# Shared experts of all four blocks in the first block, the bias of a chunk in quarters of the array, the target row added on GpSimd, five weight buffers, another order in the last block

## The chip, the cores and the metric

One core of a Trainium2 chip runs the kernel. The metric is the device time of one execution in microseconds (us), taken as the median of several runs. The engines are named as in the profile: PE (TensorE matmul), PEld (its weight load), DVE (VectorE), ACT (ScalarE), POOL (GpSimd) and SP (SyncE, which issues most DMAs).

## The reference, cut to what matters

Two layers over 2048 tokens (8 sequences of 256) of 128 features. Layer 0 is a small state space model beside a gated feed-forward net. Layer 1 is a test-time-training attention (16 heads of 64, chunks of 64 tokens) beside a mixture of 8 experts (2 per token) with one shared expert:

```
xn = layernorm(x);  x = x + L0_attn(xn) + L0_ffn(xn)
xn = layernorm(x);  x = x + L1_attn(xn) + L1_moe(xn)

# L0_attn, its short part
xp = h @ xp_w.T + xp_b;  a = exp(-exp(xp[..., :16]));  b = silu(xp[..., 16:]) * sum(h)

# L1_attn: for each head, chunk after chunk, W and b carried on
Z1 = xk @ W + b;  x_hat = (Z1 - mean) / std
grad_output = gamma * x_hat + beta - (xv - xk)
gxh = grad_output * gamma
grad_x = (64 * gxh - sum(gxh) - x_hat * sum(gxh * x_hat)) / (64 * std)
W = W - (eta * xk).T @ grad_x;   b = b - sum(eta * grad_x)
Zq = xq @ W + b;  out = xq + gamma * (Zq - mean) / std + beta;   y = out @ wo

# L1_moe
routed = sum over the 2 best experts e of share_e * (gelu(xf @ w1[e] + b1[e]) @ w2[e] + b2[e])
shared = (gelu(xf @ sw1 + sb1) @ sw2 + sb2) * 0.1
```

## The kernel before, in words

Features lie on partitions and tokens in the free dimension, in four blocks `i` of 512 tokens. Layer 0 runs first for all blocks (0 to 226 us of the trace). Layer 1 then runs block after block, each in four chunks `c` of 64 positions of two sequences, so 16 chunks of a recurrence. Every engine has a program written out by hand, and semaphores join them; nothing reorders the work. PSUM has 8 banks of 512 columns: banks 0 and 1 hold `Z1`, 2 and 3 hold `Zq`, bank 7 sums the output of a block, and banks 4 to 6 are a ring of three that all other products take in the order of the list `ring`.

One chunk goes like this. `keys_through` makes `Z1` with 32 matmuls of 64x64, on top of a bias that `key_bias` has put in the bank (a matmul of a -1 block matrix `M_NEG` with the running sum `esum`, whose 128 rows it adds up within each half). ACT squares it, DVE and POOL make the deviation (`key_variances`, a power on POOL), and DVE goes through `gradients`: `normal`, `scaled`, `shifted`, `by_normal`, `summed`, `along`, `less_along`, `less_mean`, `stepped`, `totalled`, each in two halves `p` of 8 heads (even and odd heads, "by parity"). `stepped` releases `updates` on PE (32 matmuls of 64x64 into two ring banks), from which DVE's `weights` make the new W, and the next `keys_through` follows. In `to_next` PE runs `key_bias` for half 0, `updates`, `key_bias` for half 1, `keys_through`. The query side lags behind: `queries_through` (with its own bias, line 901), squares, `query_variances`, `query_deviations` on POOL, `normalise_queries` on DVE, then `turn_queries` (transposes) on PE, and at last `project_rest` into bank 7.

The tokens' target `xv - xk` comes from `project_targets`: three matmuls in fp32r (a high and a low half) and a fourth with 33 rows (`both` and `shift`, line 805) that adds gamma times beta. The shared expert is `shared_up` (12 fp32r matmuls per block) and, in `project_out`, a matmul with `wqo` and four with `sw2`.

The experts' work is cut into 39 tiles of 128 token slots. GpSimd scatters the tokens to DRAM by expert during block 0 (`scatter_rows`, 32 indirect DMAs) and gathers the results during block 3 (`gather_rows`, 32 more). A step of `tiles` runs `tile_down(k - 2)` and `tile_up(k)`; `STEPS` says how many steps stand in which chunk (5 in chunk 3 of block 0, then 4, 2, 6, 5, 5, 2, 6, 5, 1). Each tile needs 512 KB of weights in one of three buffers `wtile`, which SP loads by `weights_in(k)` once the tile three before has been used:

```
def weights_in(k):
    if k >= 3:
        sp.wait_ge(r_pe, ring_no["y", k - 3, 0] + 1)
```

## Time and profile before

| | us |
|---|---|
| median of 3 runs | 779.86 (771.16 to 780.84) |
| the profiled execution | 780.24 |
| its span, first to last instruction | 778.1 |
| mean granted TensorE clock in it | 0.917 of 2.4 GHz |

The profile is of one execution. The span is what the rows below divide up; 2.1 us lie around it. A float32 matmul stands in the trace as two records and an fp32r matmul as one. Ends of matmuls are modelled, so the step from start to start is what one costs in a stream, and the mean duration is not.

### The profile page before, as it was taken

How to read it: one execution, taken by the hardware profiler on the slowest of the kernel's cores; microseconds unless marked ns; L12 is line 12 of the kernel's file. 1: busy time of each engine (PE TensorE's matmuls, PEld its weight loads, DVE VectorE, ACT ScalarE, POOL GpSimd, SP SyncE). 2: the span in 40 equal slices, each digit the busy share in tenths (PEclk: the TensorE clock that was granted, in tenths of full speed). 3: DMA queues.
4: the chain of work that ended last, by engine and by line, in shares of the span. 5: the costliest groups of instructions: out<-in, count | busy, mean ns of one | idle time of the engine just before them, and what ended most of it. 6: DMA issues, size and time to landing. Idle time of an engine off the chain costs nothing.

```text
span 778.1 us, 13167 instructions
## 1 busy us (share of the span) xinstructions
PE 678.8 (87%) x5295; PEld 440.4 (57%) x5295; DVE 413.1 (53%) x833; ACT 306.5 (39%) x607; POOL 232.6 (30%) x174
## 2 busy tenths in 40 slices
PE   4999999999999196889899888988997889898776
PEld 2445443434546174477656767765676666565565
DVE  0612604525223877885564918272674648848562
ACT  1353255343355132155324634542454353144313
POOL 1291000010002578841030323101130311658471
PEclk9998999999989688699899977988999999998978
DMA  7900000000000010241411333132114220001010
GB/s 284 366 1 13 2 0 13 1 0 14 0 14 1 21 36 32 82 149 56 136 42 41 96 96 110 63 101 83 33 60 130 66 68 16 16 28 34 23 41 28
DMA packets 34431, 46.64 MB, mean 60 GB/s; under 512 B 3371, under 2 KB 19395, under 8 KB 33988
## 3 DMA queue, kind: packets, MB, share of 16 engines
q1 hardware_dynamic: 32324, 41.61, 16.3%
q0 software_dynamic: 2048, 4.20, 1.8%
q8 instruction: 42, 0.69, 0.3%
q14 instruction: 17, 0.14, 0.1%
HBM read 36.30 MB, written 9.50 MB: 59 GB/s over the span
## 4 chain that ended last, share of the span: by engine, by line
PE 76%; DVE 10%; ACT 4%; POOL 4%; issue 3%; DMA 2%; SPq 0%; ACTq 0%; DVEq 0%; POOLq 0%
PE ps L787 10%; PE ps L727 7%; PE ps L739 7%; PE ps L874 6%; PE ps L840 5%; PE ps L883 4%; PE ps L848 4%; PE ps L914 4%; PE ps L933 3%; PE ps L901 3%; PE ps L812 3%; POOL xs_dram L606 2%; PE ps L716 2%; PE ps L928 2%; PE ps L717 2%
## 5 line engine op out<-in xcount | busy, mean ns | idle before, releaser
L593 POOL TENSOR_TENSOR small<-small 128x8 f32<-128x8 f32 x32 | 52.7, 1661 | 205.3 <-DVE small L1492 205.3
L636 POOL TENSOR_TENSOR small<-small 128x8 f32<-128x8 f32 x32 | 52.0, 1642 | 64.9 <-DVE small L1484 64.9
L549 POOL TENSOR_TENSOR small<-small 128x4 f32<-128x4 f32 x8 | 8.7, 1093 | 198.3 <-DVE small L1316 198.3
L874 PEld LDWEIGHTS ps<-wst,work 64*64 64x64 f32 x1792 | 52.6, 141 | 25.1 <-issue 17.9
L840 PE MATMUL ps<-xgT,wtile 128*128 128x128 f32 x312 | 46.2, 296 | 21.4 <-issue 12.8
L1193 ACT ACTIVATE work<-ps,b1t 128x128 f32<-128x128 f32 x156 | 44.6, 368 | 47.5 <-PE ps L840 47.5
L1166 ACT ACTIVATE sq<-ps 128x512 f32<-128x512 f32 x32 | 19.2, 600 | 97.9 <-PE ps L874 97.6
L874 PE MATMUL ps<-wst,work 64*64 64x64 f32 x1792 | 56.5, 228 | 0.3 <-DVE wst L1516 0.3
L727 PE MATMUL ps<-work,l 128*128 128x512 f32 x128 | 56.6, 595 | 0.0
L739 PE MATMUL ps<-work,l 128*128 128x512 f32 x128 | 56.2, 593 | 0.0
L840 PEld LDWEIGHTS ps<-xgT,wtile 128*128 128x128 f32 x312 | 41.6, 207 | 24.0 <-issue 20.9
L606 POOL DMA_INDIRECT xs_dram<-wtile,pos x32 | 44.7, 1397 | 16.8 <-issue 16.8
L883 PE MATMUL ps<-l,mats 128*128 128x512 f32 x48 | 32.5, 766 | 19.5 <-DVE l L1566 19.5
L848 PE MATMUL ps<-wtile,work 128*128 128x128 f32 x312 | 46.9, 298 | 0.0
L1483 DVE TENSOR_REDUCE small<-sq 128x8 f32<-128x512 f32 x32 | 21.8, 681 | 47.2 <-ACT sq L1166 47.2
L848 PEld LDWEIGHTS ps<-wtile,work 128*128 128x128 f32 x312 | 42.6, 209 | 2.5 <-issue 1.4
L1516 DVE TENSOR_TENSOR wst<-wst,ps 128x512 f32<-128x512 f32 x24 | 16.4, 688 | 50.3 <-PE ps L914 49.6
L617 POOL DMA_INDIRECT got<-ys_dram,pos x32 | 40.3, 1260 | 9.4 <-issue 9.4
L739 PEld LDWEIGHTS ps<-work,l 128*128 128x128 f32 x128 | 24.2, 190 | 30.1 <-issue 30.1
L914 PEld LDWEIGHTS ps<-l 64*64 64x64 f32 x1024 | 32.6, 151 | 14.0 <-issue 8.5
L812 PE MATMUL ps<-mats,sq 128*128 128x128 f32 x128 | 20.8, 315 | 22.4 <-DVE sq L1498 22.4
L727 PEld LDWEIGHTS ps<-work,l 128*128 128x128 f32 x128 | 24.0, 190 | 28.7 <-issue 28.7
(220 smaller groups left out, 1334.4 us busy)
## 6 DMA issues: line engine op xcount, KB each, us to landing
wtile<-in_mw SPq DMA_DIRECT2D x78, 256.0 KB, 3.0
xs_dram<-ybuf SPq DMA_DIRECT2D x1, 2560.0 KB, 19.7
xg<-xs_dram SPq DMA_DIRECT2D x10, 256.0 KB, 3.7
ys_dram<-ybuf SPq DMA_DIRECT2D x10, 256.0 KB, 3.7
l<-in_h SPq DMA_DIRECT2D x2, 1024.0 KB, 7.3
x_sb<-in_xT SPq DMA_DIRECT2D x4, 256.0 KB, 4.7
x_dram<-x_sb SPq DMA_DIRECT2D x4, 256.0 KB, 2.4
acc<-x_dram SPq DMA_DIRECT2D x1, 1024.0 KB, 4.9
```

Of the source, the lines that this page charges most:

```text
L593: pool.tensor_tensor(small[:, 240 + 8 * p:248 + 8 * p], small[:, 224 + 8 * p:232 + 8 * p], small[:, 384:392], ALU.pow).then_inc(q_r.sem, 1)
L606: pool.indirect_dma_start(xs_dram, bass.IndirectOffsetOnAxis(ap=pos[:, s * NT + j:s * NT + j + 1], axis=0), xtok[:, j, :], None).then_inc( ...
L636: pool.tensor_tensor(small[:, 16 + 8 * p:24 + 8 * p], small[:, 8 * p:8 * p + 8], small[:, 384:392], ALU.pow).then_inc(z_r.sem, 1)
L727: mm = pe.matmul(to[m], h1[:, k, m * P:(m + 1) * P], u0[:, k], start=(k == 0), stop=(k == KC - 1), skip_group_check=True)
L739: mm = pe.matmul(to[m], h2[:, k, m * P:(m + 1) * P], g1[:, k], start=(k == 0), stop=(k == KC - 1), skip_group_check=True)
L787: mm = pe.matmul(to, left(l), right(r), start=(n == 0), stop=(closed and n == 2))
L840: mm = pe.matmul(to[:, f * P:(f + 1) * P], wtile[:, k % 3, 0, f * P:(f + 1) * P], xgT[:, n % 2, t * P:(t + 1) * P], start=True, stop=True)
L848: mm = pe.matmul(to[:, 0:P], hidt[:, k % 2, f], wtile[:, k % 3, 1, f * P:(f + 1) * P], start=(f == 0), stop=(f == KC - 1))
L874: mm = pe.matmul(ps[64 * b:64 * b + 64, at:at + HD], x[r, q, fr:fr + CH], w(r, b, q), start=False, stop=True, skip_group_check=True)
L883: pe.matmul(bank(p), mat(M_NEG), by_parity(esum if c else e_init, p), start=True, stop=False, skip_group_check=True)
L914: mm = pe.matmul(to[b][64 * p:64 * p + 64, q * HD:(q + 1) * HD], ktok[r, nat], eg[r, nat], start=True, stop=True, skip_group_check=True)
L1193: ins = act.activation(hidt[:, k % 2, f], src[:, f * P:(f + 1) * P], ACT.Gelu, bias=b1t[:, k * KC + f:k * KC + f + 1])
```

## The change

- `weights_in(k)` has five buffers (`WBUF`): two more lie in `got`, the buffer of the gathered rows, which is used in block 3 alone. It waits for tile k - 5.
- `shared_up` and the new `shared_down` run for all four blocks in block 0: blocks 0 and 1 in chunk 0, block 2 in chunk 1, block 3 in chunks 1 and 2. `shared_up` is one float32 matmul per bank in place of three fp32r. The sum of a block is copied to `got` by ACT (`shared_in`) and added to `acc` by DVE (`add_shared`); `project_out` keeps only its matmul with `mb2`.
- The bias of a chunk is put in by four matmuls of 64 rows and 64 columns of the array (`bias`) in place of two with the full array; for the odd heads the halves of `esum` are stored crossed, so that the four use the four different quarters. `key_bias` stands as a whole behind `updates`, and the query's bias (`query_bias`) ahead of `turn_queries`.
- The target row (`gb`, gamma times beta) is added by GpSimd in `shift_targets`, two additions of 128x512 per chunk; the 33-row matmuls go. `wt`, `gg`, `gb`, `e_init`, `esum` and `eg` are stored by parity, so that half `p` is one run of 512 columns; their loads are cut into pieces of 256 bytes.
- The bias `xp_b` of layer 0 comes in through ACT instead of through a one-row matmul.
- Places change: `project_out` and `project_rest` come earlier or in two parts, in block 3 the gathered rows stand behind other work, and `normalise_queries(3, 2)` stands ahead of `add_routed` and `weights` on DVE.

```diff
+        WBUF = 5
+        def shared(i):
+            return got[:, i // 2].rearrange("p k d -> p (k d)")[:, i % 2 * NB:(i % 2 + 1) * NB]
+        def wbuf(k):
+            n = k % WBUF
+            return wtile[:, n] if n < 3 else got[:, n - 1].rearrange("p (a k) d -> p a (k d)", a=2)
...
             def weights_in(k):
-                if k >= 3:
-                    sp.wait_ge(r_pe, ring_no["y", k - 3, 0] + 1)
+                if k >= WBUF:
+                    sp.wait_ge(r_pe, ring_no["y", k - WBUF, 0] + 1)
...
+            def shift_targets(i, c):
+                for p in range(2):
+                    t = ttok[:, c % 2, p * QD:(p + 1) * QD]
+                    pool.wait_ge(r_act, taken_no["t", i, (c, p)])
+                    pool.tensor_tensor(t, t, gb[:, p * QD:(p + 1) * QD], ALU.add).then_inc(z_tt.sem, 1)
...
                     rows(i, c)
+                    if c + 1 < NCH:
+                        shift_targets(i, c + 1)
+                    elif i + 1 < NBLK:
+                        shift_targets(i + 1, 0)
...
                 for k in range(DC):
-                    pe.matmul(to, xp_w[:, k], hs[:, k], start=(k == 0), stop=False)
-                pe.matmul(to, xp_b, ones, start=False, stop=True).then_inc(a_xp.sem, 1)
+                    mm = pe.matmul(to, xp_w[:, k], hs[:, k], start=(k == 0), stop=(k == DC - 1))
+                mm.then_inc(a_xp.sem, 1)
...
-                    pe.matmul(to, both[:, :], by_parity(shift, p), start=False, stop=True).then_inc(r_pe, 1)
...
+            def shared_down(i):
+                if i:
+                    pe.wait_ge(s_in, i)
+                pe.wait_ge(r_act, taken_no["su", i, KC - 1])
+                pe.wait_ge(ld_m, 16)
+                pe.matmul(bank(7), wqo[:, :], xn[:, i * NB:(i + 1) * NB], start=True, stop=False, skip_group_check=True)
                 for f in range(KC):
-                    product(free("su", i, f), lambda s: sw1[:, s, f * P:(f + 1) * P],
-                            lambda s: xb_s[:, s]).then_inc(r_pe, 1)
+                    mm = pe.matmul(bank(7), sw2[:, f], hid[:, f], start=False, stop=(f == KC - 1),
+                                   skip_group_check=True)
+                mm.then_inc(s_out, 1)
...
+            def bias(to, sums):
+                for p in range(2):
+                    for b in range(BPB):
+                        a = 1 - b if p else b
+                        pe.matmul(ps[64 * b:64 * b + 64, (to + p) * NB:(to + p + 1) * NB],
+                                  mats[64 * a:64 * a + 64, M_NEG * P + 64 * a:M_NEG * P + 64 * a + 64],
+                                  sums[64 * a:64 * a + 64, p * QD:(p + 1) * QD], start=True, stop=False,
+                                  skip_group_check=True).then_inc(z_bias, 1)
+                biased[to] += 1
...
             def to_next(i, c):
-                key_bias(i, c + 1, 0)
                 updates(i, c)
                 if i == 0 and c == 0:
                     shares_turned()
-                key_bias(i, c + 1, 1)
+                key_bias(i, c + 1)
                 keys_through(i, c + 1)
...
                 turn_keys(i, 2)
-                if i:
-                    shared_up(i)
+                if i == 0:
+                    shared_up(3)
                 tiles(steps_of(i, 2, 0, 1))
+                query_bias(i, 1)
                 turn_queries(i, 0)
                 queries_through(i, 1)
...
-                act.activation(ssm[0:NST, 0], xp[0:NST], ACT.Exp).then_inc(a_ex.sem, 1)
-                act.activation(ssm[0:NST, 1], xp[32:32 + NST], ACT.Copy).then_inc(a_ex.sem, 1)
+                act.activation(ssm[0:NST, 1], xp[32:32 + NST], ACT.Identity, bias=xp_b[32:32 + NST]).then_inc(a_ex.sem, 1)
+                act.activation(ssm[0:NST, 0], xp[0:NST], ACT.Exp, bias=xp_b[0:NST]).then_inc(a_ex.sem, 1)
...
+                    if p == 0:
+                        tt(esum[:, ev], past_sum[:, ev], eg[:, ev], ALU.add).then_inc(z_es.sem, 1)
+                    else:
+                        tt(half_of(esum, 0), half_of(past_sum, 0), half_of(eg, 1), ALU.add)
+                        tt(half_of(esum, 1), half_of(past_sum, 1), half_of(eg, 0), ALU.add).then_inc(z_es.sem, 1)
```

How the order changes is seen at three places. On PE, in chunk 0 of block 0 and at the start of chunk 1, the program before has the shared expert of block 0 (names `xb_s,sw`), the ranks of the routing (`sq,acc`), then bias half, `updates` (64x64 from `l`), bias half, `keys_through` (`wst,work`), `turn_keys`, the query projection (`xb_s,wq`) and the query's bias:

```order
L787 MATMUL ps<-xb_s,sw 128x512 x12
L958 MATMUL ps<-sq,acc 128x128
L959 MATMUL ps<-acc 128x128
L960 MATMUL ps<-sq,acc 128x8
L883 MATMUL ps<-l,mats 128x512
L914 MATMUL ps<-l 64x64 x32
L965 MATMUL ps<-mats,sq 128x128
L883 MATMUL ps<-l,mats 128x512
L874 MATMUL ps<-wst,work 64x64 x32
L812 MATMUL ps<-mats,work 128x128 x8
L787 MATMUL ps<-xb_s,wq 128x512 x24
L901 MATMUL ps<-l,mats 128x512 x2
```

In the changed program the same place reads as follows, from behind the ranks on (`xn,sw` is `shared_up`, `xn,wqo` and `work,sw` are `shared_down`):

```order
L853 MATMUL ps<-xn,sw 128x512 x4
L861 MATMUL ps<-xn,wqo 128x512
L863 MATMUL ps<-work,sw 128x512 x4
L853 MATMUL ps<-xn,sw 128x512 x2
L861 MATMUL ps<-xn,wqo 128x512
L863 MATMUL ps<-work,sw 128x512 x4
L967 MATMUL ps<-l 64x64 x32
L1015 MATMUL ps<-mats,sq 128x128
L925 MATMUL ps<-l,mats 64x512 x4
L917 MATMUL ps<-wst,work 64x64 x32
L840 MATMUL ps<-mats,work 128x128 x8
L925 MATMUL ps<-l,mats 64x512 x4
```

The shared work of two blocks fills the place ahead of `updates`, the bias is one group of four behind it, and the query's bias has moved ahead of the query projection. On POOL, from chunk 0 of block 0 on, the program before alternates the powers (`small<-small`, line 636 for keys, 593 for queries) with the scatters:

```order
L636 TENSOR_TENSOR small<-small 128x8 x2
L606 DMA xs_dram<-wtile,pos 5120x128 x12
L636 TENSOR_TENSOR small<-small 128x8 x2
L606 DMA xs_dram<-wtile,pos 5120x128 x12
L593 TENSOR_TENSOR small<-small 128x8 x2
L636 TENSOR_TENSOR small<-small 128x8 x2
```

and the changed program has two additions to the targets (`x_sb<-x_sb,gb`) behind each group of scatters:

```order
L660 TENSOR_TENSOR small<-small 128x8 x2
L628 DMA xs_dram<-wtile,pos 5120x128 x12
L610 TENSOR_TENSOR x_sb<-x_sb,gb 128x512 x2
L660 TENSOR_TENSOR small<-small 128x8 x2
L628 DMA xs_dram<-wtile,pos 5120x128 x12
L610 TENSOR_TENSOR x_sb<-x_sb,gb 128x512 x2
L615 TENSOR_TENSOR small<-small 128x8 x2
L660 TENSOR_TENSOR small<-small 128x8 x2
```

So the powers stand one pair of additions later in the queue. On ACT, in layer 0, the functions on `xp` of a block before:

```order
L1119 ACT_TABLE_LOAD
L1119 ACTIVATE work<-ps 16x512
L1120 ACTIVATE work<-ps 16x512
L1121 ACTIVATE work<-ps 16x512
L1122 ACTIVATE work<-ps 16x512
```

and after:

```order
L1182 ACTIVATE work<-ps,small 16x512
L1183 ACT_TABLE_LOAD
L1183 ACTIVATE work<-ps,small 16x512
L1184 ACTIVATE work<-ps 16x512
L1186 ACTIVATE work<-work 16x512
```

The table load has moved behind the first of them, which waits for `xp`.

## Rows read from the trace of the kernel before

**Rows 1.** The page: busy us, share of the span and instructions of each engine.
```profile
PE 678.8 (87%) x5295; PEld 440.4 (57%) x5295; DVE 413.1 (53%) x833; ACT 306.5 (39%) x607; POOL 232.6 (30%) x174
```

**Rows 2.** Stretches: us; busy PE, PEld, DVE, ACT, POOL; granted clock; DMA share; GB/s.
```profile
246.00:332.00 86.00, 58.60 (x697) 40.16 (x696) 67.70 (x150) 23.33 (x39) 62.79 (x44) 0.78 0.12 39
332.00:360.00 28.00, 25.46 (x243) 19.73 (x241) 18.24 (x36) 16.61 (x38) 6.94 (x5) 0.94 0.40 123
360.00:643.50 283.50, 254.45 (x2563) 192.64 (x2561) 158.28 (x301) 123.90 (x303) 55.67 (x36) 0.92 0.25 79
643.50:748.20 104.70, 91.45 (x962) 61.26 (x961) 79.06 (x151) 33.75 (x67) 59.60 (x41) 0.93 0.08 21
```

**Rows 3.** PE's groups: busy us, mean ns of one, then idle us before and releaser.
```profile
L840 PE MATMUL ps<-xgT,wtile 128*128 128x128 f32 x312 | 46.2, 296 | 21.4 <-issue 12.8 <-DMA wtile<-in_mw 6.5 <-ACT ybuf L1201 1.5
```

**Rows 4.** Timeline, SP and PE, chunk 1 of block 1: start, us, what, idle before.
```profile
441.86 0.38 SPq L497 DMA_DIRECT2D wtile<-in_mw  x1
...
444.88 0.79 PE L840 MATMUL ps<-xgT,wtile 128*128 128x128 f32 x5 [2.42 <-issue]
```

**Rows 5.** Timeline of PE at the end of block 0: keys, targets, two biases.
```profile
345.75 5.86 PE L787 MATMUL ps<-xb_s,wk 128*128 128x512 f32 x24
351.45 1.05 PE L848 MATMUL ps<-wtile,work 128*128 128x128 f32 x8
...
353.59 0.95 PE L787 MATMUL ps<-wt,xb_s 128*128 128x512 f32 x3
...
354.89 0.97 PE L787 MATMUL ps<-wt,xb_s 128*128 128x512 f32 x3
...
356.21 1.98 PE L883 MATMUL ps<-e_init,mats 128*128 128x512 f32 x4
358.12 1.91 PE L874 MATMUL ps<-w_init,work 64*64 64x64 f32 x64
```

**Rows 6.** Line 874 alone in windows of 0.02 us: how many are in flight.
```profile
358.70:358.72 0.02, 0.02 (x8) 0.02 (x6) 1.00 0.00 0
359.02:359.04 0.02, 0.02 (x12) 0.02 (x8) 1.00 0.00 0
```

**Rows 7.** Waits in total: us, times, longest.
```profile
PE ps L812 <- DVE sq L1498: 22.4, 12, 5.7
...
PE ps L883 <- DVE l L1566: 19.5, 3, 15.1
```

**Rows 8.** Timeline of PE in the last chunk of block 3.
```profile
724.73 1.91 PE L914 MATMUL ps<-l 64*64 64x64 f32 x64
...
727.62 1.91 PE L874 MATMUL ps<-wst,work 64*64 64x64 f32 x64
...
732.38 1.09 PE L812 MATMUL ps<-mats,sq 128*128 128x128 f32 x8 [1.82 <-DVE sq L1498]
...
748.23 1.03 PE L914 MATMUL ps<-l 64*64 64x64 f32 x28 [0.96 <-DVE l L1560]
```

**Rows 9.** Timeline of layer 0: one group of DVE, beside POOL's work and without it.
```profile
167.13 2.21 DVE L1321 TENSOR_SCALAR got<-mats,small 128x128 f32<-128x128 f32 x4 [1.12 <-POOL small L549]
167.74 1.32 POOL L587 TENSOR_TENSOR xb_s<-xn,xb_s 128x512 fp32r<-128x512 f32 x1
...
237.72 0.88 DVE L1321 TENSOR_SCALAR got<-mats,small 128x128 f32<-128x128 f32 x4 [1.12 <-POOL small L549]
```

**Rows 10.** Timeline of POOL in chunk 1 of block 0: power, scatters, powers.
```profile
281.86 3.51 POOL L636 TENSOR_TENSOR small<-small 128x8 f32<-128x8 f32 x2 [2.71 <-DVE small L1484]
...
305.14 3.28 POOL L593 TENSOR_TENSOR small<-small 128x8 f32<-128x8 f32 x2
308.40 3.23 POOL L636 TENSOR_TENSOR small<-small 128x8 f32<-128x8 f32 x2
```

**Rows 11.** Timeline of ACT in layer 0, block 0.
```profile
58.41 1.28 ACT L1119 ACT_TABLE_LOAD   x1
60.44 0.59 ACT L1119 ACTIVATE work<-ps 16x512 f32<-16x512 f32 x1 [0.75 <-PE ps L756]
```

234 lines of the change are left out of this document (139 added, 95 removed).

## The prediction

> **What bounds the kernel now.** Read the busy shares first [rows 1]: PE is busy for 87% of the span and DVE for 53%. Then go by stretch [rows 2], since the share is an average over different limits. In blocks 1 and 2 (360 to 643.5 us) PE is busy for 254 of 283.5 us and DVE for 158: PE is the bound, and PE time taken away there is gained as long as nothing else is late. From 246 to 332 us (chunks 0 to 2 of block 0) PE is busy for 59 of 86 us, at a mean granted clock of 0.78, while DVE has 68 and POOL 63: there the recurrence sets the pace, and PE has room. Block 3 (643.5 to 748.2) lies between, with PE 91 and DVE 79 of 105.
>
> How fast can the recurrence go once PE is out of its way? The last chunk shows it [rows 8]: from the start of `keys_through` (727.62) to that of `updates` (748.23), which waits for DVE's `stepped`, pass 20.6 us. 1.4 of these are two reductions of `query_variances` that only chunk 3 has inside. From `updates` to the next `keys_through` pass 2.9 us (724.73 to 727.62). So a chunk that DVE sets takes about 20.6 - 1.4 + 2.9 = 22.1 us, while blocks 1 and 2 take 283.5 / 8 = 35.4. There is much to win in between.
>
> **Weight buffers.** `tile_up` has idle time of 21.4 us ahead of it [rows 3]. Part of it is called "issue", but the timeline shows it to be weights: the second load of a tile is issued at 441.86 and PE starts at 444.88, 3.0 us later and after 2.42 us of idle time [rows 4]. It is issued only once the tile three before has been used, one step of about 1.8 us (8 + 8 records of 128 columns) ahead of its need. With five buffers it is issued three steps ahead, 5.4 us, which covers 3.0 us and SP's own work. I take 20 us, and 10 as the lower end, should the loads of one group of steps crowd each other.
>
> **Targets.** From the first matmul of one half to that of the next pass 1.30 us (353.59 to 354.89) with the 33-row matmul in between [rows 5]. 24 fp32r matmuls take 5.70 us (345.75 to 351.45), 0.24 each, so three take 0.71. The fourth thus costs 0.59 us, more than twice a full one, as the array shape changes before and behind it. 32 of them are 19 us, 9.4 in blocks 1 and 2.
>
> **Shared expert.** A float32 matmul of 512 columns takes 1.91 / 2 = 0.95 us with a change of shape (356.21 to 358.12 for two [rows 5]), some 0.9 in a stream. Blocks 1 and 2 lose 24 fp32r (5.7 us) and 2 x 5 float32 (9.0): 14.7 us. Block 3 loses the same once more. Block 0 gets 16 + 20 of them, 32 us, less the 7 that it had. This is not free everywhere: chunk 0 has a wait of 15.1 us there [rows 7], which 15.6 - 2.8 us of new work fill; chunk 1 and 2 had about 1 + 6 and 3 us of waits, with the 4 + 4 us of the others' new work beside savings of their own. I take block 0's first three chunks as unchanged by it: PE comes to `updates` about when DVE does, and stays at the higher clock, which makes `updates` and `keys_through` shorter by up to 3 us, but POOL gives that back (below). If the cover fails, the stretch loses up to 8 us.
>
> **Bias in quarters.** The size of this term rests on whether four matmuls in four quarters of the array run side by side. The trace does show that different halves do: line 874 goes from rows 0 to 63 of the array to rows 64 to 127 in the middle, and where it does, 12 records are in flight in place of 8 [rows 6]. So a bias of four quarters should take one matmul's time, 0.9 us, in place of 1.8. The query bias (16 of them) has more in it: it moves ahead of `turn_queries`, where PE waits for DVE anyway, 22.4 us in 12 waits [rows 7] and 1.82 in [rows 8], so nearly all of its 1.8 us goes from the path: 8 x 1.8 = 14.4 us in blocks 1 and 2. Of the key bias the first half (0.95) is on the path where PE is late, ahead of `updates`; the second half hides behind DVE's `weights` between `updates` and `keys_through`, and so should the new group. That gives 6 x 0.95, and 2 x 0.9 in the first chunks of a block: 7.5 us. Bounds: with no overlap between the two matmuls of one bank, 1.8 us per bias and 20 us lost over the kernel; with better luck nothing more, as the rest is hidden.
>
> Behind the row stands a rule that speaks against this step. The Trainium skill (TensorEngine Tiling (Array Packing), Gotcha 1: PSUM Pressure) says that different row tiles cannot use the same PSUM bank at the same time; the first two quarters of `bias` are in different rows and write one bank, in different partitions. By that rule a bias takes two turns. No row here shows such a pair: line 874 changes its bank with its rows. It is a rival below.
>
> **Target row on GpSimd.** It adds 2 x 16 = 32 additions of 128x512 to POOL's queue, 1.32 us each by the nearest row (line 587 [rows 9]). Who is blocked? In layer 0 a group of four on DVE takes 2.21 us beside line 587 and 0.88 without POOL [rows 9]: DVE lost the whole of POOL's instruction. So each addition can hold a DVE instruction for 1.3 us, 2.6 us per chunk, if it falls into `gradients`. It comes after the chunk's `project_targets`, which PE reaches late where PE is the bound (no cost) and early where DVE is (full cost). A chunk that DVE sets thus takes 22.1 + 2.6 = 24.7 us. Bounds: 22.1 and 24.7; I take the upper one, since DVE has hardly any pause there. The Trainium skill (SBUF — State Buffer, Who interferes with whom) names the same: a two-input VectorE operation and a GpSimd operation that reads SBUF exclude each other for a whole instruction. The sum is the same by it.
>
> POOL's own queue: in chunk 1 of block 0 the power for keys starts at 281.86, then come 12 scatters to 305.1, the query's powers, and the next keys' power at 308.40 [rows 10], which DVE is waiting for. The two additions stand in between and make it 2.6 us later; this eats what chunk 0 gains. In block 3 chunks 1 and 2 have 12 gathers each, so a round of POOL is 3.3 + about 18 + 2.6 + 3.3 = 28 us there, more than 24.7: POOL sets these two.
>
> **Layer 0.** `xp` loses its one-row matmul (1.1 us), but the table load, which ran at 58.41 before the wait for `xp` [rows 11], now stands behind the first function. ACT waited 0.75 us for that matmul; now it waits for nothing there but loads the table 1.28 us on the path: -0.75 + 1.28 = +0.5 at most, +0.35 with the shorter sequence, x4 = +1.4 us. The targets and the first bias before 246 us give 2 back. Sum: -1.
>
> **The sum.** 332 to 360 us (28.0): one query bias 1.8, a key bias 0.9, targets 1.2, weights 0.7: -4.5. Blocks 1 and 2: 20 (weights, of which 0.7 are already used) + 9.4 + 14.7 + 14.4 + 7.5 + 3.6 (two waits of 1.8 ahead of `turn_queries` that `project_rest` now fills) = 69. The granted clock is 0.92 there [rows 2], so 16% or 45 us run at the lower level (1.2 GHz); most follows the waits for weights, and half of it is worth something: 9 us more. 283.5 - 78 = 205.5, or 25.7 per chunk, which is just above the 24.7 that DVE allows, so hardly any gain is capped. I take 206. Block 3: PE has 60 to 65 us of work left for 105, so it goes by the others: 24.5 (as now) + 28 + 28 + 19 = 99.5, -5. After 748.2: the query bias and the wait for `normalise_queries` go from the path, -4. Together -1 + 0 - 4.5 - 77.5 - 5 - 4 = -92. The profiled execution had 780.2 us (the median of the runs is 779.86, the same): **688 us**.
>
> **The rivals.** (A) The forecast, 688. (B) The two quarters of one bank take turns: a bias takes 1.8 us; against A 12 key biases lose 0.9 each, the first ones 3 x 0.9, the query's about half of 16 x 0.9: +20, 708. For it: no row shows such a pair. Against: [rows 6] show shared use of everything else. (C) DVE isn't held by POOL, since the additions fall into its waits: about eight chunks win 2.6 us, 20 in all, 668. (D) PE waits more often for DVE, and each wait lowers the clock, as in 246 to 332 us (0.78): `updates`, bias and `keys_through` together take 3 us longer at the lower level, and they are on the recurrence. In eight chunks +24, 712. (E) The side on which it is slower: the clock stays at its lower level for most of blocks 1 and 2, as small quarter matmuls and waits take the place of full ones. PE's work of some 190 us there would take 380; the change loses its gain of 92 us from the point where half of that work runs at 1.2 GHz. Against: 0.92 now, with 64x64 matmuls in plenty. All of it: 860. (F) The change doesn't do what it says for weights, as SP's queue or the DMAs are too slow: +14, 702.
>
> **How the numbers follow.** Chances: A 0.5, B 0.16, C 0.15, D 0.12, E 0.03, F 0.04. The range of 8 in 10 reaches from C with a little more (660) to D with as much (724). About 2% is what a measurement of this kernel can tell from no change. All cases but E are faster by more than that; I leave as much for no change, for what I have not seen: 0.94, 0.03, 0.03.
>
> **What the profile of the changed kernel would show.** The waits of `tile_up` for weights gone (below 3 us). Line 925 in groups of four, with the next line 0.95 to 1.1 us behind its start; 1.9 would be B, 3.6 would be all four in turn. In chunk 0 of block 0 shared work in place of the 15 us wait, with the clock at 1. From `keys_through` to `updates` 19 to 22 us in block 3; DVE instructions of 1.3 us and more above their 0.69 beside line 610 on POOL, or none (C). Between the starts of POOL's first powers in chunks 1, 2 and 3 of block 3 about 28 us. In layer 0 the same length within 2 us. I would be wrong by most if PE's clock fell, or if several small waits of PE for ACT and the ring of three banks, which I have put at nothing, add up.

## The result, and the profile after

The changed kernel takes 709.54 us (median of 10 runs, 705.49 to 713.64), against 775.04 us before on the same chips (10 runs, 771.16 to 784.39): a ratio of 0.9155 (95% interval 0.9114 to 0.9195), 8.5% faster. The forecast was 688 us with a range of 660 to 724. Its profiled execution took 706.38 us, with a span of 704.5. The two profiled executions (780.24 and 706.38) lie 73.9 us apart and the medians 65.5, since the one of before lies above its median. So the stretches below show some 8 us more gain than the medians do, and no run says in which of them these 8 us lie.

The page of the changed kernel has this row of engines (it answers to [rows 1]):

```profile
PE 622.3 (88%) x5415; PEld 414.0 (59%) x5415; DVE 437.3 (62%) x853; ACT 306.8 (44%) x611; POOL 274.0 (39%) x198
```

The shares say little. What tells where the time went is a cut at the same five places of both programs: the first `keys_through`, that of block 1, that of block 3, the last `updates`, the end. Before (columns as in [rows 2]):

```profile
0.00:245.90 245.90, 228.33 (x628) 109.31 (x628) 81.46 (x184) 100.81 (x138) 37.51 (x40) 0.97 0.16 56
245.90:358.10 112.20, 82.26 (x872) 58.14 (x871) 85.89 (x184) 39.34 (x76) 69.73 (x48) 0.82 0.19 60
358.10:641.60 283.50, 254.45 (x2561) 192.63 (x2560) 158.26 (x300) 123.90 (x303) 55.67 (x36) 0.92 0.25 79
641.60:748.20 106.60, 93.35 (x1025) 63.09 (x1025) 79.13 (x151) 34.34 (x68) 59.60 (x41) 0.94 0.08 21
748.20:778.10 29.90, 20.38 (x212) 17.20 (x212) 8.35 (x15) 8.13 (x22) 10.08 (x10) 0.77 0.14 45
```

and after:

```profile
0.00:260.10 260.10, 231.69 (x622) 112.27 (x623) 78.67 (x184) 101.22 (x138) 33.73 (x34) 0.93 0.17 53
260.10:368.90 108.80, 94.22 (x953) 61.16 (x954) 93.94 (x190) 49.53 (x92) 77.90 (x55) 0.94 0.22 72
368.90:576.80 207.90, 200.80 (x2596) 165.29 (x2597) 172.85 (x310) 115.94 (x295) 82.25 (x53) 0.98 0.33 103
576.80:679.30 102.50, 77.94 (x1032) 59.56 (x1033) 83.02 (x154) 32.07 (x64) 70.06 (x49) 0.82 0.08 22
679.30:704.50 25.20, 17.69 (x216) 15.69 (x216) 8.86 (x16) 8.03 (x22) 10.03 (x9) 0.84 0.17 53
```

| stretch | forecast | measured | difference |
|---|---|---|---|
| up to the first keys | -1 | +14.2 | +15.2 |
| block 0 | -4.5 | -3.4 | +1.1 |
| blocks 1 and 2 | -77.5 | -75.6 | +1.9 |
| block 3 | -5 | -4.1 | +0.9 |
| after the last updates | -4 | -4.7 | -0.7 |
| sum | -92 | -73.6 | +18.4 |

So the layer that the change hardly touches lost 14 us, and behind it each stretch of this pair came out within 2 us of its forecast (how much of that is luck is told further down). Against the medians the forecast gain of 92 us is 26.5 too large. In blocks 1 and 2 TensorE was busy for 200.8 us in place of 254.5 and idle for 7.1 in place of 29.1.

**Where the first stretch lost its time.** Two places. The first is the end of each block of layer 0. ACT's functions on `xp` and the output matmul (line 795) of block 1, in the changed kernel's timeline:

```profile
119.83 0.68 ACT L1182 ACTIVATE work<-ps,small 16x512 f32<-16x512 f32 x1 [1.90 <-PE ps L783]
120.53 1.28 ACT L1183 ACT_TABLE_LOAD   x1
121.82 0.68 ACT L1183 ACTIVATE work<-ps,small 16x512 f32<-16x512 f32 x1
...
126.50 1.40 PE L795 MATMUL ps<-work,xgT 16*128 16x512 f32 x2 [2.42 <-DVE work L1523]
```

and that matmul before:

```profile
124.22 1.09 PE L767 MATMUL ps<-work,xgT 16*128 16x512 f32 x2 [0.84 <-DVE work L1447]
```

The table load stands between two functions that both have their input. TensorE waits 2.42 us in place of 0.84, and the matmul takes 1.40 in place of 1.09 because its clock has fallen. Over the four blocks the waits grew from 5.2 us (the first row here) to 11.5 (the row of line 795 under **Waits**), and the last of these matmuls, that of block 3, starts at 232.73 in place of 224.74:

```profile
PE ps L767 <- DVE work L1447: 5.2, 4, 1.8
```

```profile
224.74 1.49 PE L767 MATMUL ps<-work,xgT 16*128 16x512 f32 x2 [1.77 <-DVE work L1447]
```

```profile
232.73 1.81 PE L795 MATMUL ps<-work,xgT 16*128 16x512 f32 x2 [3.35 <-DVE work L1523]
```

The second place is the layer norm of block 3, the last before the recurrence. GpSimd, DVE and TensorE there:

```profile
247.23 2.48 POOL L610 TENSOR_TENSOR x_sb<-x_sb,gb 128x512 f32<-128x512 f32 x2 [49.20 <-ACT x_sb L1300]
249.66 1.02 POOL L573 TENSOR_TENSOR small<-small 128x4 f32<-128x4 f32 x1
250.72 0.87 DVE L1397 TENSOR_SCALAR got<-mats,small 128x128 f32<-128x128 f32 x4 [6.15 <-POOL small L573]
251.65 2.08 PE L712 MATMUL ps<-got,mats 128*128 128x512 f32 x2 [4.44 <-DVE got L1397]
```

and the same matmul before:

```profile
240.21 1.13 PE L684 MATMUL ps<-got,mats 128*128 128x512 f32 x2
```

The norm's power (line 573) had its input at 244.6, but `shift_targets(0, 0)` stands ahead of it in GpSimd's queue, waiting for ACT's copy of the targets. TensorE stands still for 4.44 us, and its matmul (line 712) then takes 2.08 us for what took 1.13 before, at the clock's lower level (1.2 GHz; the mean granted clock from 247 to 262 us is 0.66). From the last matmul of layer 0 to the first keys pass 27.4 us (232.7 to 260.1) in place of 21.2 (224.7 to 245.9).

**The bias.** One group in chunk 2 of block 1, and line 925 alone in a window of 0.02 us:

```profile
450.47 1.09 PE L925 MATMUL ps<-l,mats 64*64 64x512 f32 x8 [0.40 <-DVE l L1653]
451.81 1.91 PE L917 MATMUL ps<-wst,work 64*64 64x64 f32 x64 [0.26 <-DVE wst L1598]
```

```profile
450.48:450.50 0.02, 0.02 (x4) 0.02 (x4) 1.00 1.05 410
```

All four quarters are in flight 0.02 us after the first began. The group takes 1.09 us. The next line starts 1.34 us behind the group's start, where 0.95 to 1.1 was forecast and 1.9 would be rival B: TensorE stands idle for 0.26 us, which the profile puts to DVE's `weights` here and to the group itself at 12 other places (2.9 us in all). So rival B is out. The rule that the prediction weighed, that of the Trainium skill (TensorEngine Tiling (Array Packing), Gotcha 1: PSUM Pressure), does not hold for this pair: the first two quarters are in different rows, write one bank in different partitions, and run together. The measurement decides.

**Waits of TensorE and DVE.** The largest in the changed kernel (columns as in [rows 7]); none of `tile_up` for weights is among them, where 21.4 us stood in [rows 3]:

```profile
PE ps L967 <- DVE l L1642: 22.0, 6, 8.1
PE ps L795 <- DVE work L1523: 11.5, 4, 3.4
PE ps L712 <- DVE got L1397: 6.8, 2, 4.4
```

The first are `updates` waiting for `stepped`, the recurrence. GpSimd does hold DVE where they meet, in chunk 2 of block 1:

```profile
444.39 4.45 POOL L610 TENSOR_TENSOR x_sb<-x_sb,gb 128x512 f32<-128x512 f32 x2 [9.37 <-ACT x_sb L1300]
...
446.07 1.65 DVE L1642 TENSOR_TENSOR l<-l,small 128x512 f32<-128x512 f32 x1
```

`stepped` takes 1.65 us in place of 0.69, 0.96 more where 1.3 was expected, and the two additions 4.45 in place of 2.5. And GpSimd's round in block 3, from chunk 1's key powers to chunk 2's, took 28.2 us, where 28 was forecast:

```profile
607.09 3.23 POOL L660 TENSOR_TENSOR small<-small 128x8 f32<-128x8 f32 x2 [0.68 <-DVE small L1560]
...
635.27 3.23 POOL L660 TENSOR_TENSOR small<-small 128x8 f32<-128x8 f32 x2
```

The sum of block 3 hides two errors, though. From keys to keys its chunks take 26.7, 28.0 and 24.2 us, and the last one 23.6 to its `updates`; with the same cut the forecast was 26.4, 28, 28 and 19. From `keys_through` to `updates` pass 21.4, 25.0, 19.0 and 23.6 us, where 19 to 22 was forecast, at a mean granted clock of 0.82 in place of 0.94.

### The profile page after: what moved, and what is told of

Its sections match the earlier page's. It is cut to its first block, busy times and chain, and to the rows that moved or that the text cites. A ratio compares the mean times of both kernels' runs of the same rounds, so it can differ in the third digit from the quotient of the medians.

```text
span 704.5 us, 13497 instructions
## 1 busy us (share of the span) xinstructions
PE 622.3 (88%) x5415; PEld 414.0 (59%) x5415; DVE 437.3 (62%) x853; ACT 306.8 (44%) x611; POOL 274.0 (39%) x198
## 4 chain that ended last, share of the span: by engine, by line
PE 63%; DVE 19%; POOL 9%; ACT 4%; issue 3%; DMA 1%; SPq 0%; ACTq 0%; DVEq 0%; POOLq 0%
PE ps L815 8%; PE ps L755 8%; PE ps L767 8%; PE ps L917 5%; PE ps L983 4%; PE ps L880 3%; PE ps L888 3%; PE ps L967 3%; PE ps L925 3%; PE ps L840 2%; POOL small L615 2%; PE ps L744 2%; POOL got L640 2%; DVE small L1626 2%; PE ps L741 2%
## 5 line engine op out<-in xcount | busy, mean ns | idle before, releaser
L610 POOL TENSOR_TENSOR x_sb<-x_sb,gb 128x512 f32<-128x512 f32 x32 | 45.5, 1443 | 163.0 <-ACT x_sb L1300 162.9
L917 PEld LDWEIGHTS ps<-wst,work 64*64 64x64 f32 x1792 | 54.4, 144 | 24.5 <-DVE wst L1598 14.3
L917 PE MATMUL ps<-wst,work 64*64 64x64 f32 x1792 | 58.1, 232 | 7.6 <-DVE wst L1598 3.0
L967 PE MATMUL ps<-l 64*64 64x64 f32 x1024 | 36.2, 244 | 23.5 <-DVE l L1642 22.0
L967 PEld LDWEIGHTS ps<-l 64*64 64x64 f32 x1024 | 34.1, 156 | 28.4 <-issue 24.6
L628 POOL DMA_INDIRECT xs_dram<-wtile,pos x32 | 44.6, 1393 | 14.4 <-issue 14.4
L925 PE MATMUL ps<-l,mats 64*64 64x512 f32 x224 | 38.4, 720 | 5.8 <-DVE sq L1574 4.4
L1221 ACT ACTIVATE work<-ps 128x512 f32<-128x512 f32 x32 | 17.4, 595 | 56.7 <-PE ps L840 56.7
L1487 DVE SCALAR_TENSOR_TENSOR work<-ps,cols,work 128x512 f32<-128x512 f32 x16 | 12.0, 751 | 33.3 <-ACT work L1157 33.3
```

Of the source, the lines that this page charges most:

```text
L610: pool.tensor_tensor(t, t, gb[:, p * QD:(p + 1) * QD], ALU.add).then_inc(z_tt.sem, 1)
L628: pool.indirect_dma_start(xs_dram, bass.IndirectOffsetOnAxis(ap=pos[:, s * NT + j:s * NT + j + 1], axis=0), xtok[:, j, :], None).then_inc( ...
L917: mm = pe.matmul(ps[64 * b:64 * b + 64, at:at + HD], x[r, q, fr:fr + CH], w(r, b, q), start=False, stop=True, skip_group_check=True)
L925: pe.matmul(ps[64 * b:64 * b + 64, (to + p) * NB:(to + p + 1) * NB], mats[64 * a:64 * a + 64, M_NEG * P + 64 * a:M_NEG * P + 64 * a + 64], ...
L967: mm = pe.matmul(to[b][64 * p:64 * p + 64, q * HD:(q + 1) * HD], ktok[r, nat], eg[r, par], start=True, stop=True, skip_group_check=True)
```

## The experiments

All ratios are against the kernel before, run on the same chip; there are 4 runs of each kernel, and 10 of e12. The kernels ran in groups on different chips (e1 to e4, e5 to e8, e9 to e11, e12), and the median of before lies between 770.45 and 777.31 in them, so a few microseconds between two medians of different groups say little. The profile is of one execution each. How far executions of one program scatter is seen where several kernels have a stretch in common: in blocks 1 and 2 the changed kernel, e1, e2, e3 and e8 are the same and take 207.9, 204.2, 207.8, 207.4 and 205.8 us.

| run | median us | ratio (95% interval) |
|---|---|---|
| changed kernel | 709.54 | 0.9155 (0.9114 to 0.9195) |
| e1 Exp first | 701.07 | 0.9093 (0.9020 to 0.9166) |
| e2 power first | 699.82 | 0.9055 (0.8993 to 0.9118) |
| e3 both | 690.50 | 0.8934 (0.8866 to 0.9003) |
| e4 three buffers | 733.38 | 0.9514 (0.9437 to 0.9591) |
| e5 = e3, short additions | 682.51 | 0.8795 (0.8717 to 0.8872) |
| e6 = e3, full bias | 702.48 | 0.9054 (0.8983 to 0.9125) |
| e7 = e3, two quarters | 701.66 | 0.9074 (0.8998 to 0.9149) |
| e8 = e3, shared 32 columns | 694.41 | 0.8978 (0.8917 to 0.9038) |
| e9 before, no target row | 754.10 | 0.9775 (0.9684 to 0.9867) |
| e10 before, five buffers | 738.51 | 0.9543 (0.9427 to 0.9659) |
| e11 = e3, query bias late | 696.80 | 0.9034 (0.8959 to 0.9109) |
| e12 before, shared 32 columns | 780.16 | 1.0046 (0.9993 to 1.0098) |

**e1: the table load.**

```diff
-                act.activation(ssm[0:NST, 1], xp[32:32 + NST], ACT.Identity, bias=xp_b[32:32 + NST]).then_inc(a_ex.sem, 1)
                 act.activation(ssm[0:NST, 0], xp[0:NST], ACT.Exp, bias=xp_b[0:NST]).then_inc(a_ex.sem, 1)
+                act.activation(ssm[0:NST, 1], xp[32:32 + NST], ACT.Identity, bias=xp_b[32:32 + NST]).then_inc(a_ex.sem, 1)
```

The waits of the two functions behind them follow the new order.

> The changed kernel, with one edit in layer 0: of ScalarE's functions on xp, the Exp stands ahead of the Identity again, so that its table load can run before xp is there. In the trace of the changed kernel layer 0's last output matmul (line 795) starts at 232.7 us, 8.0 later than before, and TensorE's four waits ahead of that line have grown from 5.2 to 11.5 us. Theory 1 (the table load stands on the path, and the longer pause takes TensorE's clock down too): the waits shrink by 1.2 to 1.4 us each, the matmul starts at 224 to 227, and the kernel takes 6 to 9 us less than the changed one. Theory 2 (the load costs its 1.28 us each and the clock falls for another reason): the kernel takes 4 to 5.5 us less. Theory 3 (the pause comes from the one-row matmul that is gone, TensorE merely waiting earlier): no difference, within 2 us.

The median is 8.5 us below that of the changed kernel, but the intervals of the ratios overlap (0.9093 against 0.9155, which is 4.8 us). The traces are clearer. The last output matmul of layer 0 starts at 225.0 us in place of 232.7, and TensorE's waits ahead of line 795 fell by 4.1 us:

```profile
PE ps L795 <- DVE work L1523: 7.4, 4, 2.5
```

The other 3.6 us are TensorE's busy time, which up to there is 206.8 us in place of 210.4, as its clock stays up: two of the four matmuls take 1.09 us again, where only 1.40 to 2.04 stood. One trace alone would not show this, as that place scatters by 4 us for the same program. But the three kernels with the Identity first (the changed one, e2, e4) have 11.5 us of these waits and their matmul at 232.7 to 237.2, and the seven with the Exp first have 7.4 us and 225.0 to 229.2. So the place of the table load costs some 7 us, 4.1 of them as waits. That is theory 1.

**e2 and e3: the norm's power, and both.**

```diff
             spreads(1, 2)
-            shift_targets(0, 0)
             spreads(1, 3)
+            shift_targets(0, 0)
```

> The changed kernel, with one edit on GpSimd: the power of the last layer norm (block 3, line 573) stands ahead of the first two additions to the targets. In the changed kernel's trace the power runs at 249.66, some 5 us after its input is there at 244.6, as the additions ahead of it wait for ScalarE and run 2.5 us; TensorE then waits 4.4 us for DVE, and its clock is 0.66 from 247 to 262. Theory 1 (the queue on GpSimd delays the norm, and the pause takes the clock down): the first chunk's keys start 4 to 7 us earlier and the kernel takes 4 to 7 us less. Theory 2 (only the wait, the clock stays low all the same): 3 to 3.5 us less. Theory 3 (the time is given back in chunk 0, which something else sets): less than 1.5 us.

> The changed kernel with both edits, the Exp ahead of the Identity and the norm's power ahead of the additions. If layer 0 and the last norm are what the prediction missed (14.2 us later at the first chunk's keys, where -1 was forecast), the two add up: the keys of the first chunk start at 246 to 250 in place of 260.1, and the kernel takes 10 to 15 us less than the changed one, 693 to 699 us. If the time is given back behind them (GpSimd's scatters or DVE set chunk 0 to 2 of block 0 by an absolute time), it gains under 6 us. It would also be the faster kernel of all.

e2's median is 9.7 us lower, more than any theory had (in the ratios 0.9055 against 0.9155, which is 7.8 us, and the intervals just touch). In its trace 17.9 us pass from the last output matmul (237.23) to the first keys (255.16), in place of 27.4. These two lengths are steady: 27.4 stands in the changed kernel, e1 and e4, and 17.9 in e2, e3, e5 and e8. Of the 9.5 us, 4.4 are the wait; the rest is the clock, which doesn't fall in the norm. The first keys of e2's profiled execution come only 5.0 us earlier, since its layer 0 ended 4.5 us later, with nothing changed there.

With both edits the first keys come at 244.25, earlier than before the change (245.94), and the median is 19.0 us below that of the changed kernel, about the sum of the two (18.2); the traces give about 7 and 9.5. TensorE's timeline of e3, to be compared with the row at 251.65 above:

```profile
226.33 1.09 PE L795 MATMUL ps<-work,xgT 16*128 16x512 f32 x2 [2.48 <-DVE work L1523]
...
238.99 1.02 PE L712 MATMUL ps<-got,mats 128*128 128x512 f32 x2
...
244.25 1.91 PE L917 MATMUL ps<-w_init,work 64*64 64x64 f32 x64 [0.26 <-PE ps L925]
```

Nothing is given back behind it: block 0 takes 109.1 us (108.8), blocks 1 and 2 207.4 (207.9). At 690.5 us, e3 has the lowest median of all kernels that leave nothing out, and it is faster than the changed kernel (0.8934 against 0.9155, intervals apart). It gains 85.5 us on the kernel before (776.02 on its chip), where the forecast had 92 and the changed kernel gained 65.5: the two edits are 20 of the 26.5 us that were missing.

**e4 and e10: the weight buffers**, taken from the changed kernel (e4, the edit below) and given to the kernel before (e10).

```diff
-        WBUF = 5
+        WBUF = 3
```

> The changed kernel with three weight buffers in place of five, all else as it is. The prediction put this term at 20 us, 10 at the lower end. Theory 1 (each load is issued one step ahead and lands 3 us later, so TensorE waits in every group of steps, as before): 12 to 22 us slower than the changed kernel, nearly all between 369 and 577 us, with waits of tile_up for wtile. Theory 2 (in the changed kernel the recurrence already sets the chunks of blocks 1 and 2, so the waits fill pauses): less than 6 us slower. Theory 3 (more than the term: the waits also take the clock down from 0.98 to about 0.92 there): over 22 us slower.

> The kernel before with one part of the change alone: five weight buffers, two of them in the buffer of the gathered rows. In the changed kernel going back to three buffers cost 23.8 us, 23.3 of them in blocks 1 and 2. Theory 1 (the waits for weights stand on TensorE's path here too; the prediction said 20 and 10 at the lower end): 15 to 24 us faster than before, in blocks 1 and 2. Theory 2 (the term is worth it only once the other waits are gone, since here part of it hides behind waits for the recurrence): 5 to 12 us. Theory 3: nothing, under 4 us.

e4 lost 23.8 us. By its size that is the edge of theory 3, by its mechanism theory 1: blocks 1 and 2 took 23.4 us longer, 20 of them idle time. Its row of `tile_up` has the waits of [rows 3] again:

```profile
L880 PE MATMUL ps<-xgT,wtile 128*128 128x128 f32 x312 | 45.2, 291 | 24.0 <-issue 15.0 <-DMA wtile<-in_mw 6.2 <-ACT xgT L1253 1.5
```

e10 gained 32 us (770.45 to 738.51), more than all its theories. Its blocks 1 and 2:

```profile
357.50:601.40 243.90, 234.68 (x2563) 179.12 (x2562) 158.10 (x300) 123.22 (x303) 55.67 (x36) 0.99 0.29 88
```

Against the row of before (283.5 us, busy 254.45) the idle time fell from 29.1 to 9.2 us, which is the 20 of the prediction; and the busy time fell by 20 as well, for the same instructions, as the granted clock rose from 0.92 to 0.99. That second 20 is an upper bound. The profiled execution of before took 780.24 us, 9.8 above the median that before has on e10's chip, and so the profiled pair lies 42.6 us apart where the medians lie 32 apart: some 10 us of the clock's part may be the scatter of that one execution, and 10 to 20 are left. In e4 the idle time rose by 20 us (7.1 to 27.1) and the busy time by 3.4 only, at a clock of 0.97. So the waits for weights cost 20 us in both kernels, and what they cost through the clock differs between them.

**e5: GpSimd's additions over 8 columns in place of 512.**

```diff
-                    pool.tensor_tensor(t, t, gb[:, p * QD:(p + 1) * QD], ALU.add).then_inc(z_tt.sem, 1)
+                    pool.tensor_tensor(t[:, 0:8], t[:, 0:8], gb[:, p * QD:p * QD + 8], ALU.add).then_inc(z_tt.sem, 1)
```

> Base is the kernel with both edits (e3). GpSimd's 32 additions to the targets run over 8 columns in place of 512 (the target row is left out but for these columns); all waits stay. The prediction charged an addition 2.6 us per chunk where DVE sets it, by holding DVE, and 2.6 where GpSimd's queue sets it. Theory 1 (both prices are real): chunks 0 to 2 of block 0 and the chunks of block 3 get 1.5 to 2.6 us shorter each, the kernel 10 to 20 us, with DVE's stretched instructions beside line 610 gone. Theory 2 (C: the additions fall into DVE's waits, the queue has room): under 4 us. Theory 3 (only the queue counts): 2 to 3 us each in the chunks with scatters or gathers (chunks 0 and 1 of block 0, 1 and 2 of block 3), 6 to 10 us in all.

8.0 us less in the medians; the intervals of e3 and e5 overlap a little. By stretch, in one trace each: block 0 -0.6, blocks 1 and 2 -6.4, block 3 -2.5, tail +2.3. `stepped` (line 1642), the DVE instruction that meets the additions most, in the changed kernel and in e5 (busy us, mean ns):

```profile
L1642 DVE TENSOR_TENSOR l<-l,small 128x512 f32<-128x512 f32 x32 | 25.9, 808 | 0.6
```

```profile
L1642 DVE TENSOR_TENSOR l<-l,small 128x512 f32<-128x512 f32 x32 | 22.2, 694 | 0.5
```

The blocking is real: 3.7 us on this line, and DVE's busy time over all lines fell by 14.0 us from e3 to e5 (438.2 to 424.2), 5.7 of them in blocks 1 and 2. If each of the 32 additions held DVE for its 1.3 us, it would be 42. Chunks 0 and 1 of block 0 keep their 29.6 and 27.3 us to the tenth: the queue on GpSimd does not set them, which speaks against theory 3, whose size (6 to 10) would fit. So it is theory 1, below its size (8.0 for 10 to 20).

**e6 and e7: the form of the bias.** e6 puts in two matmuls of the full array, e7 keeps four but in two quarters; both store `esum` uncrossed.

```diff
-                        a = 1 - b if p else b
+                        a = b
```

> Base is the kernel with both edits (e3). The bias is put in by two matmuls of the full array again, at the places that the change gave them; esum's odd halves are stored uncrossed. In the changed kernel's trace the four quarters start within 0.02 us of each other, and the next matmul stands 1.35 us behind the group's start. Theory 1 (a bias costs 1.9 us in this form, so each of 32 costs 0.55 more, and those of blocks 1 and 2 are on the path): 5 to 10 us slower in blocks 1 and 2, 6 to 14 in all. Theory 2 (most of the prediction's gain came from the places, the bias being hidden behind DVE): under 3 us slower. Theory 3 (one matmul type without a change of shape to the next projections saves what the overlap loses): no difference or faster.

> Base is the kernel with both edits (e3). The halves of esum are stored uncrossed and the four matmuls of a bias use two quarters of the array only, each twice. Theory 1 (a quarter does one matmul at a time, others run beside it): the group takes 1.8 to 1.9 us to the next line's start where it took 1.1 to 1.35, and the kernel takes 6 to 12 us more, as with full matmuls. Theory 2 (the gain doesn't need the crossing): the same time within 3 us, and the group's start-to-next as before.

In the medians they are 12.0 and 11.2 us above e3. Two groups of e7 and one of e6 in chunk 2 of block 1 (1.09 in the changed kernel):

```profile
436.43 1.88 PE L925 MATMUL ps<-l,mats 64*64 64x512 f32 x7
438.46 1.91 PE L917 MATMUL ps<-wst,work 64*64 64x64 f32 x64
...
443.20 1.93 PE L925 MATMUL ps<-l,mats 64*64 64x512 f32 x8
```

```profile
438.94 1.98 PE L923 MATMUL ps<-l,mats 128*128 128x512 f32 x4
441.07 1.91 PE L917 MATMUL ps<-wst,work 64*64 64x64 f32 x64
```

A quarter does one matmul at a time (at the start of e7's second group two matmuls are in flight, where the changed kernel has four), and the crossing is what makes the form pay. Blocks 1 and 2 take 213.2 us (e6) and 214.0 (e7), 5.7 and 6.6 more than e3's, and above the 204.2 to 207.9 of the kernels with the four quarters. Of the rest of their profiled executions' loss 3.7 to 4.7 us stand ahead of the first keys, where only one bias stands and the kernels scatter by as much (244.2 to 249.8 in the six with the same layer 0).

**e11: the query's bias behind `turn_queries` again.**

```diff
-                query_bias(i, 1)
                 turn_queries(i, 0)
+                query_bias(i, 1)
```

(and the same at the four other places)

> Base is the kernel with both edits (e3). The query's bias stands again behind turn_queries, and behind project_queries for chunk 0, so just ahead of queries_through. The prediction put the move and the quarters together at 14.4 us for eight query biases of 1.8 us in blocks 1 and 2, because TensorE waits ahead of turn_queries anyway. Theory 1 (the bias fills a wait there): each of the eight costs its 1.1 to 1.35 us again, 8 to 12 us in blocks 1 and 2 and 2 to 4 in the tail and elsewhere. Theory 2 (in the changed kernel TensorE no longer waits ahead of turn_queries, or the bias only moves the wait): under 4 us in all.

The median is 6.3 us above e3's, with overlapping intervals and on another chip; in the profiled execution 5.5 us of the difference stand ahead of the first keys, which the edit does not touch. Blocks 1 and 2 take 205.5 us, no more than the kernels with the bias in front: theory 2. The kernel says why the move can't fill a wait. `query_bias` of chunk c + 1 writes the banks that `normalise_queries` of chunk c reads, so it waits for the same count of that function (`q_n`) as `turn_queries` of chunk c:

```
def query_bias(i, c):
    pe.wait_ge(q_n.sem, q_n.at(i, 2 * c) if c else q_n.before(i, 2 * NCH))
...
def turn_queries(i, c):
    pe.wait_ge(q_n.sem, q_n.at(i, 2 * c + 2))
```

With the bias in front, the bias does the waiting (changed kernel, first row); with the bias behind, `turn_queries` does (e11, second row):

```profile
PE ps L925 <- DVE sq L1574: 4.4, 2, 2.5
```

```profile
PE ps L840 <- DVE sq L1574: 6.2, 2, 4.3
```

What made the 22.4 us in 12 waits of [rows 7] go is other work that the change puts between `turn_keys` and `turn_queries`: `project_out` in chunk 0, `project_rest` in chunk 1, a step of tiles in chunk 3. This is read from the order; no run takes that work out again.

**e9: the kernel before without its 33-row matmuls.**

```diff
-                    product(to, lambda s: xb_s[:, s, c * P:(c + 1) * P], lambda s: by_parity(wt[:, s], p), False)
-                    pe.matmul(to, both[:, :], by_parity(shift, p), start=False, stop=True).then_inc(r_pe, 1)
+                    product(to, lambda s: xb_s[:, s, c * P:(c + 1) * P], lambda s: by_parity(wt[:, s], p)).then_inc(r_pe, 1)
```

> The kernel before with one part left out: the 33-row matmuls that add gamma times beta to the targets (32 of them; the target row is missing from the result). The prediction gave each 0.59 us from the step of 1.30 us between the halves' starts, 19 us in all, 9.4 of them in blocks 1 and 2. Theory 1 (each costs 0.59 us where TensorE is the bound, and is partly hidden elsewhere): blocks 1 and 2 shorter by 8 to 11 us, the kernel by 9 to 14. Theory 2 (PE only waits elsewhere, for weights or DVE): less than 5 us. Theory 3 (more than its time, through the clock): over 16 us.

16.4 us less in the medians. The interval of the ratio (0.9684 to 0.9867) stands for 10 to 24 us, so it doesn't separate theory 1 (9 to 14) from theory 3 (over 16), and it is not clear that the gain is above 2%. All 32 matmuls come to 19 us by the prediction, so the kernel as a whole gained no more than their own time. In the profiled pair blocks 1 and 2 are 17.4 us shorter, with TensorE busy for 19.4 us less and the clock at 0.96 in place of 0.92: 9.4 us of matmuls and up to 10 of clock, with the same caution about the profiled execution of before as in e10.

**e8 and e12: the shared expert over 32 columns**, in e3 and in the kernel before.

```diff
-                    pe.matmul(free("su", i, f), sw1[:, f * P:(f + 1) * P], xn[:, i * NB:(i + 1) * NB],
+                    pe.matmul(free("su", i, f)[:, 0:32], sw1[:, f * P:(f + 1) * P], xn[:, i * NB:i * NB + 32],
```

> Base is the kernel with both edits (e3). The shared expert's matmuls in block 0 (line 853, 861, 863) run over 32 of 512 columns (the rest of the shared result is left out); all waits and copies stay. The prediction held these 32 us of TensorE work to be hidden in block 0. Theory 1 (they fill TensorE's waits for DVE and GpSimd): from the first chunk's keys to those of block 1 the time stays within 3 us of 109. Theory 2 (part lies on the path, above all in chunk 0 and chunk 2 where TensorE reaches updates late): 4 to 8 us shorter. Theory 3 (the work also keeps the clock up): longer, by up to 3 us, with the clock of that stretch below 0.85 in place of 0.94.

> The kernel before with its shared expert's matmuls (12 of shared_up and 5 of project_out per block) over 32 of 512 columns (the rest of the shared result is left out); all waits and copies stay. This is what blocks 1 and 2 get from the move, without what block 0 pays. The prediction put it at 14.7 us in blocks 1 and 2 and expected nothing in block 0, where the work stands in a wait. Theory 1 (the work is on TensorE's path in blocks 1 and 2): these get 12 to 18 us shorter and the kernel 14 to 22, block 3 giving a few. Theory 2 (mostly beside waits for weights and DVE): under 7 us. Theory 3 (more than its own time): over 20 in blocks 1 and 2.

Block 0 of e3, and of e8:

```profile
244.20:353.30 109.10, 94.01 (x953) 61.27 (x953) 94.09 (x190) 49.54 (x92) 77.95 (x55) 0.94 0.22 72
```

```profile
244.80:353.40 108.60, 82.36 (x952) 65.30 (x953) 92.99 (x190) 48.48 (x92) 77.24 (x55) 0.76 0.22 72
```

The same length: the shared work of four blocks is hidden there, as forecast. Without it TensorE waits, its clock falls from 0.94 to 0.76, and its other work takes longer: the busy time fell by 11.7 us only, for 32 us of matmuls cut to 32 columns. So theory 1's length came with theory 3's clock. The whole kernel was 3.9 us slower than e3 in the medians, with overlapping intervals.

e12 holds the surprise: no gain at all in the medians (780.16 against 777.31). Its edit is the same cut in the kernel before (`shared_up` and five of the matmuls of `project_out`), and it removes less than the change does: an fp32r matmul of 32 columns still costs 0.17 us (2.07 for 12, where 3.00 stood), so it takes away some 4.2 us per block, 17 in all. Its profiled execution was the fastest of ten and has 8 us less in blocks 1 and 2 than that of before (275.5 for 283.5), but of its 11.8 us ahead of that of before as a whole nothing is left in the medians, so this pair doesn't show a gain:

```profile
357.50:633.00 275.50, 246.47 (x2562) 190.67 (x2561) 158.14 (x300) 123.21 (x303) 55.73 (x36) 0.91 0.27 81
```

but the mean granted clock of its ten runs was 0.888, against 0.921 in the 13 of before. Less work with the same waits for weights and DVE went with a lower clock, which would take the gain back. That this is the cause is argued from the clocks, not shown by a run that holds the clock.

## Why the prediction was right, and where it missed

The direction and the range held, and so did the main mechanism: TensorE set blocks 1 and 2, and taking work and waits from it there is what gained. Of the 18.4 us that the profiled execution missed (26.5 in the medians), 15.2 lie in one term.

- **Layer 0 (+14.2, forecast -1): the step that failed.** It said of `xp` that ACT "waits for nothing there" and priced the table load at +0.35 us per block. ACT still waits (1.90 us ahead of the Identity), so no wait is saved, the load is on the path with its full 1.28 us, and each longer pause took TensorE's clock down. The traces put the whole at some 7 us (e1; 8.5 in the medians). And GpSimd's queue was followed in the chunks, but not at its start, where `shift_targets(0, 0)` stands ahead of the last norm's power: 9.5 us in the traces (e2; 9.7 in the medians). Both could be read from the orders of before and after, and the waiting instruction's place in the queue was the thing to look for.
- **Weights (20 us): right as a wait** (20 us of idle time in e4 and in e10), **too small as a cost**, since the clock, from 0.92 to 0.99, was worth another 10 to 20 in e10. The prediction gave 9 us of clock for all edits together.
- **Targets (9.4 in blocks 1 and 2): right for TensorE's time**, with up to as much again of clock in the profiled pair (e9); over the whole kernel the medians show 16.4 us, for 19 in the matmuls.
- **Bias (14.4 + 7.5 = 21.9): too large.** The form is worth 6 to 7 us there (e6, e7), the move of the query's bias nothing that a run shows (e11). The wrong step is that the bias would fill the wait ahead of `turn_queries`: both wait for the same count of `normalise_queries`. Buffers alone leave those waits as they were (21.1 us in 12 waits in e10). Other work that the change puts there fills them, for which the sum had only 3.6 us (`project_rest`).
- **Shared expert (14.7, and nothing paid in block 0).** The second half is shown (e8), although block 0 had not 7 us of this work before but 3, since `project_out` of a block stands in the next one. The first half, alone on the kernel before, gave nothing in the median for some 8 us removed in blocks 1 and 2 (e12); what it is worth among the other edits was not separated.
- **The sum for blocks 1 and 2 (206, measured 207.9)** came out by luck: the bias was put too large, the clock and the filled waits too small, and the profiled execution of before lay above its median. TensorE's busy time fell by 53.7 us and its idle time by 22.0. The chunk of 25.7 us was 26.0 as a mean of 22.9 to 32.4. Block 3's sum is luck too (24.2 for 28 in one chunk, 23.6 for 19 in the next).
- **GpSimd and DVE (2.6 us per chunk where DVE sets it).** The price of one meeting is of the right size (+0.96 us on one instruction of DVE, 4.45 in place of 2.5 for the two additions), but DVE loses 14.0 us by them in all and not 42; all additions together cost 8 us (e5). The Trainium skill (SBUF — State Buffer, Who interferes with whom) has the mechanism, and the trace agrees with it at 446.07.
- **Rivals.** B fell (four quarters side by side), F too (no waits for weights left). C was half right. D's mechanism, waits that take the clock down, was the real one, but it struck ahead of the recurrence and in block 3 (0.82), and in blocks 1 and 2 the clock rose (0.92 to 0.98).

## What to carry to other kernels

When an instruction that waits is put into a queue, list what stands behind it at every place where it is issued, the first one above all; here one such place cost 9.5 us of a gain of 66. A table load is free only while its engine would wait anyway, so the function that needs it should be the first after the wait. Before work is moved ahead of a wait to fill it, look what that work itself waits for: here the query's bias waits for the same thing. And price a wait of TensorE twice, as idle time and as the clock that the work around it gets: in the medians single edits came to nothing for some 17 us of their own (e12), 16 for 19 (e9) and 32 for 20 (e10).

## What the runs showed of the hardware

- Four float32 matmuls in the four quarters of the array are all in flight 0.02 us after the first started, and take 1.09 us for what two full ones take 1.98 for; each pair of them writes one bank, in different partitions; two matmuls in one quarter go one after the other (1.93).
- The same work of TensorE in blocks 1 and 2 (2561 and 2563 records) was busy for 254.5 us at a granted clock of 0.92 and for 234.7 at 0.99, with 20 us less of waits in between (before, e10).
- Cutting the shared expert's matmuls in block 0 to 32 of 512 columns took TensorE's busy time from 94.0 to 82.4 us, the granted clock from 0.94 to 0.76 and the length from 109.1 to 108.6 (e3, e8).
- An fp32r matmul of 32 columns costs 0.17 us against 0.25 for 512 (12 of them in 2.07 and in 3.00 us; e12, before).
